# Counting router picks with TensorE products, storing B by quarters of tokens, and loading exp's and log's table behind each SiLU pair

## The chip, the cores and the metric

The kernel runs on one core of one Trainium2 chip. The metric is the device time of one execution in microseconds (us). A core has five engines with queues of their own: PE (TensorE, matrix products; its weight loads are shown as PEld), DVE (VectorE), ACT (ScalarE), POOL (GpSimd) and SP (SyncE, which here only issues DMAs). An engine works through its queue in order; engines wait for each other by semaphores. PE reads operands from SBUF and writes to PSUM, which has 8 banks of 512 float32 values for each of 128 partitions.

## What is computed

The input is 4 sequences of 2048 tokens, each of 256 float32 values (8192 tokens). Two layers follow each other. The change lies in the second one:

```python
x = x + attn1(layernorm(x))        # a selective scan
x = x + moe(layernorm(x))          # two groups of 32 experts, each token picks 2 of each group

# attn1, over 512 channels (d_inner) and 16 states:
x_ssm, res = split(x @ W_in.T)
x_ssm = silu(conv1d(x_ssm) + b_conv)
B  = (x_ssm @ W_x.T)[..., 16:]                # 16 values for each token
dt = softplus(x_ssm @ W_dt.T + b_dt)
h  = exp(dt * A) * h + dt * B * x_ssm         # for every token in order
y  = h.sum(-1) + D * x_ssm
out = (y * silu(res)) @ W_out.T

# moe, for each group: the tokens are sorted by expert
scores = softmax(x2 @ router_w); weights, experts = top_k(scores, 2)
ys = (silu(xs @ wg) * (xs @ wu)) @ wd         # rows xs sorted by expert
```

## The kernel before

The first layer ends at about 2,500 us of the span. The second layer's scan works on 16 chunks of 512 tokens (`layer1_phase`). A chunk has 64 steps, one for each of 4 blocks of 128 channels and 16 states; loop `scans` (L1410 on) issues one step after another. For a step, ACT computes exp(dt * A) into one of three PSUM banks (L1451), POOL multiplies dt * x by B's row, two steps in one instruction (L1444, into a ring of 6), DVE runs the recurrence over 512 tokens (L1462), and PE turns the result and adds it up over states in PSUM (L1478, ring of 8).

Between steps the loop advances other work, written as generators that yield, in several streams at fixed rates per step: `main(c+1)` prepares the next chunk (W_in's products, convolution, SiLU, gates, B), `sizes(c+1)` computes dt, and `after_scan(c-1)` finishes the chunk before (W_out, router, places of the tokens). So the order of instructions on each engine is fixed when the program is built. A few steps before a chunk's end (its last block's state 3) the loop drains the streams until B of the next chunk is stored (`"stored"`), so that work comes in one piece there.

**B.** `main` makes B as 16 partitions by 512 tokens with 4 products (weights `W_B[:, e, :]`, 16 columns wide), ACT copies it out of PSUM (L1200), one DMA writes it to DRAM (L1202), and `fetch_rows` reads it back onto all partitions (L1404) in four DMAs. Semaphore `s_bout` counts the store; SP waits for it before the first fetch, ACT before `tmp` is used again.

**Tables.** ACT's functions come in table sets. SiLU's set lacks exp, so every SiLU pair (L1169, L1189) is preceded by a table load, and the next exp by another (L1451); before `sizes` the kernel asks for the set with exp and log (L1246).

**Picks.** `router` makes one-hot rows of the picks and sums them over the two slots into `chosen` (L1586, 128 tokens x 4 tiles x 64 experts). `after_scan` then keeps `ahead`: a copy of the sum so far (L1315) and four additions, one for each tile of 128 tokens (L1318). PE makes each pick's rank from them: `tri` times `chosen` (earlier tokens of the tile), `ones` times `ahead` (earlier tiles), and the expert's first row. DVE then selects the ranks at the picks (L1360) and sums them (L1365) into the row numbers by which POOL's indirect DMAs (L1390) write the tokens to `sorted_rows`. PE work of the background uses three PSUM banks in turn (`G.claim`).

Of the kernel before, what the change touches and what calls it, by code (L numbers as in the profile page):

```python
# [5 lines left out]
P = 128  # L6
# [961 lines left out]
def layer1_phase(nc, psum, consts, I, L, sems, Z, route_of, x_in, x_out):  # L968
# [7 lines left out]
    with ExitStack() as st, ExitStack() as early:  # L976
# [13 lines left out]
        W_B = soon("W_B", [P, EB, N])  # L990
# [9 lines left out]
        B = tmp[0:N, 1, :]  # L1000
# [83 lines left out]
        def opening():  # L1084

            sp.after(*dead)
            loaded = load(nc, s_load, [(W_in[:, :, :], I["c_W_in"]), (col_pack[:, :, :], I["c_cols"]), (W_B[:, :, :], I["c_W_B"]), (W_dt[:, :, :], I["c_W_dt"])])
# [32 lines left out]
        def main(c):  # L1120
# [20 lines left out]
            def inner(e0):  # L1141
# [25 lines left out]
                for e, i, bank, m in held:  # L1167
                    act.after(m, *scanned)
                    m_xs[e] = G.freed[i] = act.mark(nc.scalar.activation(xs_[:, e, :], bank, ACT.Silu, bias=b_conv[:, e, :]))  # L1169

# [7 lines left out]
            def gates(t0):  # L1178
# [8 lines left out]
                for t, i, bank, m in held:  # L1187
                    act.after(m, *y_marks)
                    m_gate[t] = G.freed[i] = act.mark(nc.scalar.activation(gate_[:, t, :], bank, ACT.Silu))  # L1189
                m_done["xT free", c] = m  # L1190
# [4 lines left out]
            m = pe.mark(matmuls(nc, bank[0:N, :], [(W_B[:, e, :], xs_[:, e, :]) for e in range(EB)]))  # L1195
# [4 lines left out]
            m = G.freed[i] = act.mark(nc.scalar.copy(B, bank[0:N, :]))  # L1200
            sp.after(m)
            nc.sync.dma_start(b_rows[slot], B).then_inc(s_bout, 16)  # L1202
# [5 lines left out]
        def sizes(c, gap=GAP):  # L1208
# [6 lines left out]
            def step_size(e):  # L1215
# [9 lines left out]
                if e == 1:  # L1225
                    act.engine.wait_ge(s_bout, c * 16 + 16)
# [19 lines left out]
            nc.scalar.preload_act_table_set("natural_log_exp_and_others")  # L1246
# [14 lines left out]
        def after_scan(c):  # L1261
# [47 lines left out]
            chosen = R["chosen"][:, :, :].rearrange("p (t g) e -> p t (g e)", t=TL)  # L1309
# [12 lines left out]
            pe.after(m)  # L1322
# [12 lines left out]
            if c == NCH - 1:  # L1335
# [63 lines left out]
        def fetch_rows(c, k, m):  # L1399

            if k == 0:
                sp.engine.wait_ge(s_bout, c * 16 + 16)
# [114 lines left out]
        R = router_buffers(nc, st, "c", GR, EX, TOP)  # L1517
        gate.append(sb("gate1", [P, TL, E]))
# [8 lines left out]
        dve.mark(nc.vector.memset(route.ahead[:, TL, :], 0.0))  # L1527
# [61 lines left out]
def router_buffers(nc, st, name, groups, experts, top):  # L1589
    rows = 4 * groups  # L1590
    shapes = {"peak": [P, rows], "total": [P, rows], "prob": [P, rows, experts], "best": [P, rows, 8], "index_f": [P, rows, top],
              "onehot": [P, rows, top, experts], "chosen": [P, rows, experts]}
# [31 lines left out]
class Route:  # L1624
# [3 lines left out]
    def __init__(self, nc, st, tokens, sorted_rows):  # L1628
# [11 lines left out]
        self.ahead = sb("ahead", [P, 5, Z.ne])  # L1640
# [3 lines left out]
def sorted_experts_phase(nc, psum, consts, I, L, sems, route, x_in, results, out):  # L1644
# [8 lines left out]
    weights, ones, before, ident = route.weights, route.ones, route.ahead[:, TL, :], consts["ident"]  # L1653
# [473 lines left out]
```

## Time and profile before

| | |
|---|---|
| median of 3 runs | 4891.07 us (4889.92 to 4895.48) |
| the profiled execution's own time | 4895.12 us |
| its span (first to last instruction) | 4893.3 us |
| busy over the span: PE, DVE, POOL, ACT | 4312.8, 3747.4, 3038.0, 2534.9 us |
| mean granted TensorE clock | 0.953 |

The span is the part of the time in which the trace shows instructions. A row of busy times by windows gives the stretch, its length, then busy time (and number of instructions) of PE, PEld, DVE, ACT and POOL, the granted clock, the DMA share and GB/s. A row of a group by line gives busy time and mean ns of one, then the idle time ahead. A row of waits gives the total, the count and the longest. A busy share is a mean over the three parts of the program (first layer, scan, experts), which have different limits. A row of a timeline gives start and duration, engine, line, operation, written and read names, and how many like instructions were merged; a bracket gives the idle time ahead of it and what ended that. PE's float32 product shows as two records.

### The profile page before, as it was taken

To read this page: it belongs to the slowest core of one execution; us is meant where nothing else is said; L and a number is where in the kernel's file an instruction comes from. 1 tells how busy PE (TensorE), PEld (TensorE's weight loads), DVE (VectorE), ACT (ScalarE), POOL (GpSimd) and SP (SyncE) were. 2 spreads that over 40 slices of the span, in tenths; PEclk is the share of its full clock that TensorE was granted. 3 is DMA by queue.
4 is the path that set the end of the run, shared out by engine and by line. 5 is a ranking of instruction groups with operands and counts; after the bars stand their busy time and mean duration, and the time that the engine had idled before them with its cause. 6 is when DMAs were issued, how large, how long until landed. Compare 5 with 4: busy or idle time off the path is not lost. (4 is left out here: it accounts for less than half of the span.)

```text
span 4893.3 us, 58342 instructions
## 1 busy us (share of the span) xinstructions
PE 4312.8 (88%) x18862; PEld 2819.8 (58%) x18862; DVE 3747.4 (77%) x5980; ACT 2534.9 (52%) x4881; POOL 3038.0 (62%) x1970
## 2 busy tenths in 40 slices
PE   5689999999999999998989899888988988499993
PEld 1345555555556555565655555555555555378883
DVE  6887778778778877775059988888988898545676
ACT  1244334434433433433468777777777777145552
POOL 3455555556555555553157888888888888555552
PEclk7899999999999999999999999999999999599997
DMA  4233332333333233332112211111222111496787
GB/s 145 80 106 108 105 99 92 110 99 113 103 109 96 95 110 97 106 110 98 39 64 81 74 69 71 67 70 69 91 78 74 69 67 67 156 246 208 254 285 279
DMA packets 302510, 545.46 MB, mean 111 GB/s; under 512 B 30593, under 2 KB 146561, under 8 KB 293249
## 3 DMA queue, kind: packets, MB, share of 16 engines
q1 hardware_dynamic: 274560, 466.08, 29.7%
q0 software_dynamic: 27648, 75.67, 4.3%
q8 instruction: 153, 2.51, 0.2%
q14 instruction: 149, 1.21, 0.1%
HBM read 422.71 MB, written 118.92 MB: 111 GB/s over the span
## 5 line engine op out<-in xcount | busy, mean ns | idle before, releaser
L1444 POOL TENSOR_TENSOR c_dbx<-c_dtx,c_Brep 128x1024 f32<-128x1024 f32 x512 | 1201.6, 2363 | 198.9 <-DVE c_hs L1462 100.5
L876 POOL TENSOR_TENSOR a_kv<-a_rk,a_kv 128x512 f32<-128x512 f32 x512 | 805.3, 1584 | 409.4 <-DMA a_kv<-v_rows 409.0
L1462 DVE TENSOR_TENSOR_SCAN c_hs<-psum,c_carry,c_dbx 128x512 f32<-128x512 f32 x768 | 937.3, 1266 | 122.1 <-ACT psum L1451 72.0
L885 DVE TENSOR_TENSOR_SCAN a_S<-a_decay,a_carry,a_kv 128x513 f32<-128x513 f32 x512 | 795.8, 1554 | 185.9 <-POOL a_kv L876 93.9
L1451 ACT ACTIVATE psum<-c_dt,c_cols 128x512 f32<-128x512 f32 x1024 | 697.1, 688 | 368.2 <-DVE c_hs L1462 363.4
L802 POOL TENSOR_TENSOR a_hid_e<-a_hid_e,a_g_rep 128x512 f32<-128x512 f32 x256 | 389.0, 1521 | 767.1 <-ACT a_hid_e L791 562.9
L1478 PEld LDWEIGHTS psum<-ident,c_hs 128*128 128x128 f32 x4096 | 491.6, 145 | 393.5 <-DVE c_hs L1462 216.0
L1478 PE MATMUL psum<-ident,c_hs 128*128 128x128 f32 x4096 | 616.2, 284 | 108.3 <-DVE c_hs L1462 105.0
L891 DVE TENSOR_TENSOR a_prod<-a_rk,a_S 128x512 f32<-128x512 f32 x512 | 546.9, 1068 | 70.9 <-PE psum L907 70.8
L783 PE MATMUL psum<-a_W_down,a_hid_e 128*128 128x256 f32 x2304 | 549.5, 384 | 53.9 <-POOL a_hid_e L802 29.7
L207 PE MATMUL psum<-a_xT,a_W_up 128*128 128x512 f32 x1152 | 560.7, 617 | 14.7 <-ACT a_hid_e L791 14.6
L783 PEld LDWEIGHTS psum<-a_W_down,a_hid_e 128*128 128x128 f32 x2304 | 435.8, 192 | 218.6 <-issue 81.0
L1845 POOL DMA_INDIRECT results<-d_ys,d_to_row x320 | 310.5, 970 | 236.8 <-DVE d_to_row L1945 181.2
L207 PEld LDWEIGHTS psum<-a_xT,a_W_up 128*128 128x128 f32 x1152 | 218.0, 195 | 253.3 <-issue 207.1
L791 ACT ACTIVATE a_hid_e<-psum 128x512 f32<-128x512 f32 x288 | 171.2, 595 | 339.2 <-PE psum L207 338.3
L1462 DVE TENSOR_TENSOR_SCAN c_hs<-psum,c_dbx 128x512 f32<-128x512 f32 x256 | 296.9, 1207 | 57.5 <-ACT psum L1451 21.8
L1932 PE MATMUL psum<-d_w,d_xT 128*128 x1280 | 331.9, 382 | 0.3 <-ACT d_xT L1920 0.3
L1390 POOL DMA_INDIRECT sorted_rows<-route_xn,route_to_row x256 | 261.7, 1022 | 92.0 <-issue 45.8
L1219 PE MATMUL psum<-c_xs,c_W_dt 128*128 128x512 f32 x512 | 267.2, 604 | 1.0 <-ACT c_xT L1061 0.7
L1160 PE MATMUL psum<-c_pre,c_taps 128*128 128x512 f32 x512 | 243.7, 598 | 10.9 <-ACT c_yT L1061 9.2
L207 PE MATMUL psum<-a_xT,a_w 128*128 128x256 f32 x1024 | 239.8, 382 | 12.0 <-ACT a_decay L475 8.9
L658 PE MATMUL psum<-a_w,a_hid_f 128*128 128x256 f32 x1024 | 244.4, 382 | 5.1 <-DVE a_xb L674 3.4
(266 smaller groups left out, 6829.4 us busy)
## 6 DMA issues: line engine op xcount, KB each, us to landing
a_kv<-v_rows SPq DMA_DIRECT2D x512, 256.0 KB
a_g_rep<-g_rows SPq DMA_DIRECT2D x256, 256.0 KB, 3.9
c_Brep<-b_rows SPq DMA_DIRECT2D x64, 1024.0 KB, 4.7
d_xs<-sorted_rows SPq DMA_DIRECT2D x320, 128.5 KB
d_w<-results SPq DMA_DIRECT2D x64, 512.0 KB, 11.4
d_w<-in_d_experts SPq DMA_DIRECT2D x32, 768.0 KB, 9.4
sorted_rows<-d_zeros SPq DMA_DIRECT2D x66, 128.5 KB, 6.8
a_xa<-in_L_attn_x SPq DMA_DIRECT2D x16, 512.0 KB, 4.6
```

Of the source, the lines that this page charges most:

```text
L207: last = nc.tensor.matmul(out, lhsT, rhs, start=(n == 0), stop=(n == len(pairs) - 1))
L783: m_down = nc.tensor.matmul(banks[t // 2][1][:, (t % 2) * D:(t % 2 + 1) * D], hid_e[:, r, t * P:(t + 1) * P], W_down[:, q, :], start=(q == ...
L802: hid[e - 1] = m_done["gate used", n] = pool.mark(nc.gpsimd.tensor_tensor(hid_e[:, r, :], hid_e[:, r, :], g_rep[:, n % NG, :], ALU.mult))
L876: m_kv[g] = pool.mark(nc.gpsimd.tensor_tensor(kv[:, g % NV, 1:C + 1], rk[slot][:, 1, hb, :], kv[:, g % NV, 1:C + 1], ALU.mult))
L885: m_scan[q] = dve.mark(nc.vector.tensor_tensor_scan(S[:, q % NS, :], decay[cq % 2][:, hb, :], kv[:, q % NV, :], carry[:, sq_:sq_ + 1], ALU ...
L891: m_prod[q] = dve.mark(nc.vector.tensor_tensor(prod[:, q % NP, :], rk[cq % 2][:, 0, sq_ // DK, :], S[:, q % NS, 0:C], ALU.mult))
L1444: m_dbx[g] = m_dbx[g + 1] = pool.mark(nc.gpsimd.tensor_tensor(dbx[:, r:r + 2, :], dtx[slot][:, e, :].unsqueeze(1).broadcast_to([P, 2, C]), ...
L1451: m_da[g] = act.mark(nc.scalar.activation(psum[:, DA + g % ND, :], dt[slot][:, e, :], ACT.Exp, scale=A[:, e, n:n + 1]))
L1462: m_scan[q] = dve.mark(nc.vector.tensor_tensor_scan(hs[:, q % NR, :], psum[:, DA + q % ND, :], dbx[:, q % NX, :], first, ALU.mult, ALU.add))
L1478: last = nc.tensor.matmul(psum[:, YB + e % 2, t * P:(t + 1) * P], hs[:, q % NR, t * P:(t + 1) * P], ident[:, :], is_transpose=True, start= ...
L1845: nc.gpsimd.indirect_dma_start(out=results[j // NT], in_=ys[:, j % NY, :], in_offset=None, out_offset=bass.IndirectOffsetOnAxis(ap=to_row[ ...
L1932: m = nc.tensor.matmul(bank[:, 0:2 * P], xT[:, q % N3, kb * P:(kb + 1) * P], w[:, bass.ds(at_w[q] + kb * 2 * P, 2 * P)], start=(kb == 0), ...
```

## The change

Three things change in the second layer. Picks: `chosen` now lies in `route.picked` (slots 1 to 4 of 6), the copy and the four additions are gone, PE adds the counts of earlier tiles by products of `ones` with each tile of picks and with the count of all earlier chunks, and one DVE sum over five slots makes the new count. B: it is computed as four quarters of 128 tokens on 32 partitions each (16 products; the upper 16 rows of a quarter are not used), copied as 128 x 128, and stored by four DMAs. Tables: the set with exp and log is asked for behind each SiLU pair, and before `sizes` only for the first chunk.

```diff
-        W_B = soon("W_B", [P, EB, N])
+        W_B = soon("W_B", [P, (EB + 1) * N])
-        B = tmp[0:N, 1, :]
+        B = tmp[:, 1, 0:P]
+        B_DMAS = TL
...
                     m_xs[e] = G.freed[i] = act.mark(nc.scalar.activation(xs_[:, e, :], bank, ACT.Silu, bias=b_conv[:, e, :]))
+                nc.scalar.preload_act_table_set("natural_log_exp_and_others")
...
                     m_gate[t] = G.freed[i] = act.mark(nc.scalar.activation(gate_[:, t, :], bank, ACT.Silu))
+                nc.scalar.preload_act_table_set("natural_log_exp_and_others")
...
             pe.after(*m_xs.values())
-            m = pe.mark(matmuls(nc, bank[0:N, :], [(W_B[:, e, :], xs_[:, e, :]) for e in range(EB)]))
+            for e in range(EB):
+                for t in range(TL):
+                    m = nc.tensor.matmul(bank[2 * N * t:2 * N * (t + 1), 0:P], W_B[:, e * N:(e + 2) * N], xs_[:, e, t * P:(t + 1) * P],
+                                         start=(e == 0), stop=(e == EB - 1), skip_group_check=True)
+            m = pe.mark(m)
...
-            m = G.freed[i] = act.mark(nc.scalar.copy(B, bank[0:N, :]))
+            m = G.freed[i] = act.mark(nc.scalar.copy(B, bank[:, 0:P]))
             sp.after(m)
-            nc.sync.dma_start(b_rows[slot], B).then_inc(s_bout, 16)
+            for t in range(TL):
+                nc.sync.dma_start(b_rows[slot][:, t * P:(t + 1) * P], B[2 * N * t:2 * N * t + N, :]).then_inc(s_bout, 16)
...
-            nc.scalar.preload_act_table_set("natural_log_exp_and_others")
+            if c == 0:
+                nc.scalar.preload_act_table_set("natural_log_exp_and_others")
...
-            ahead = route.ahead
-            dve.after(m, m_done.get("ahead"))
-            m = dve.mark(nc.vector.tensor_copy(ahead[:, 0, :], ahead[:, TL, :]))
-            for t in range(TL):
-                dve.after(m)
-                m = dve.mark(nc.vector.tensor_tensor(ahead[:, t + 1, :], ahead[:, t, :], chosen[:, t, :], ALU.add))
-            m_done["ahead"] = m
...
+            at_front, at_next = (TL + 1, 0) if c % 2 == 0 else (0, TL + 1)
+            all_picked = route.picked[:, min(at_front, 1):max(at_front + 1, TL + 1), :]
+            picked, in_front = route.picked[:, 1:TL + 1, :], route.picked[:, at_front, :]
             if c == NCH - 1:
-                m_all = pe.mark(matmuls(nc, counts[:, 0:NE], [(ones[:, :], ahead[:, TL, :])]))
-            pairs = [(tri[:, :], R["chosen"][:, :, :].rearrange("p r e -> p (r e)")), (ones[:, :], ahead[:, 0:TL, :].rearrange("p t e -> p (t e)"))]
+                m_all = pe.mark(matmuls(nc, counts[:, 0:NE], [(ones[:, :], all_picked[:, t, :]) for t in range(TL + 1)]))
+            nc.tensor.matmul(ranks, tri[:, :], picked, start=True, stop=False, skip_group_check=True)
+            for t in range(TL - 1):
+                nc.tensor.matmul(ranks[:, (t + 1) * NE:], ones[:, :], picked[:, t, :].unsqueeze(1).broadcast_to([P, TL - 1 - t, NE]),
+                                 start=False, stop=False, skip_group_check=True)
             if c < NCH - 1:
-                pairs.append((ones[0:1, :], route.room[0:1, :].unsqueeze(1).broadcast_to([1, TL, NE])))
-            m_rank = m_done["yT free", c] = pe.mark(matmuls(nc, ranks, pairs))
+                nc.tensor.matmul(ranks, ones[0:1, :], route.room[0:1, :].unsqueeze(1).broadcast_to([1, TL, NE]), start=False, stop=False, skip_group_check=True)
+            m_rank = m_done["yT free", c] = pe.mark(nc.tensor.matmul(ranks, ones[:, :], in_front.unsqueeze(1).broadcast_to([P, TL, NE]),
+                                                                     start=False, stop=True, skip_group_check=True))
             yield from pause(LAG)
             dve.after(m_rank)
+            if c == NCH - 1:
+                dve.after(m_all)
+            m_done["counted"] = dve.mark(nc.vector.tensor_reduce(route.picked[:, at_next, :], all_picked[:, :, :].rearrange("p t n -> p n t"), AX, ALU.add))
```

`W_B` gets 16 more columns, loaded by one more DMA at the opening of the second layer, so that a weight block of 32 columns exists for the last channel block too; the two waits on `s_bout` count four DMAs for each chunk.

## Rows read from the trace of the kernel before

**Rows 1.** Busy time by windows: opening, scan, one chunk, eight us

```profile
2380.00:2420.00 40.00, 38.30 (x122) 19.30 (x121) 5.34 (x29) 20.42 (x28) 1.50 (x2) 1.00 0.12 35
...
2500.00:4220.00 1720.00, 1519.02 (x7480) 983.10 (x7481) 1525.19 (x2076) 1288.31 (x2229) 1480.78 (x834) 0.97 0.20 70
...
2988.19:3098.05 109.86, 98.17 (x479) 63.17 (x479) 97.42 (x136) 83.08 (x144) 95.66 (x56) 0.97 0.20 73
...
2988.00:2996.00 8.00, 8.00 (x40) 5.24 (x40) 7.73 (x13) 7.72 (x10) 5.60 (x3) 1.00 0.58 230
```

**Rows 2.** Waits of DVE over ten chunks, 2988.19 to 4076.48 us

```profile
DVE c_hs L1462 <- ACT psum L1451: 61.7, 46, 3.6
```

**Rows 3.** Groups by line on DVE over the same ten chunks

```profile
L1315 DVE COPY route_ahead<-route_ahead 128x64 f32<-128x64 f32 x10 | 18.5, 1847 | 0.3
...
L1318 DVE TENSOR_TENSOR route_ahead<-route_ahead,c_chosen 128x64 f32<-128x64 f32 x40 | 9.0, 225 | 1.4
...
L1586 DVE TENSOR_REDUCE c_chosen<-c_onehot 128x256 f32<-128x512 f32 x10 | 6.7, 670 | 0.0
...
L1553 DVE TENSOR_REDUCE c_peak<-psum 128x8 f32<-128x256 f32 x10 | 4.0, 398 | 0.0
```

**Rows 4.** Timeline of DVE behind a chunk's pick sum

```profile
2988.26 0.68 DVE L1586 TENSOR_REDUCE c_chosen<-c_onehot 128x256 f32<-128x512 f32 x1
2988.97 2.34 DVE L1315 COPY route_ahead<-route_ahead 128x64 f32<-128x64 f32 x1
2991.35 1.01 DVE L1318 TENSOR_TENSOR route_ahead<-route_ahead,c_chosen 128x64 f32<-128x64 f32 x4
2992.27 2.33 DVE L1462 TENSOR_TENSOR_SCAN c_hs<-psum,c_dbx 128x512 f32<-128x512 f32 x2
...
2997.45 0.67 DVE L1488 TENSOR_TENSOR c_gate<-psum,c_gate 128x512 f32<-128x512 f32 x1
2998.03 0.68 DVE L1360 TENSOR_TENSOR c_at_pick<-c_onehot,psum 128x512 f32<-128x512 f32 x1
```

**Rows 5.** Timeline of POOL around the same place

```profile
2986.57 4.67 POOL L1444 TENSOR_TENSOR c_dbx<-c_dtx,c_Brep 128x1024 f32<-128x1024 f32 x2
2993.57 2.36 POOL L1444 TENSOR_TENSOR c_dbx<-c_dtx,c_Brep 128x1024 f32<-128x1024 f32 x1 [2.32 <-DVE c_hs L1462]
...
3009.77 2.36 POOL L1444 TENSOR_TENSOR c_dbx<-c_dtx,c_Brep 128x1024 f32<-128x1024 f32 x1 [3.47 <-DVE c_dtx L1241]
```

**Rows 6.** Timeline of ACT around the same place

```profile
2983.90 1.08 ACT L1189 ACTIVATE c_gate<-psum 128x512 f32<-128x512 f32 x2
2988.19 0.58 ACT L1200 COPY c_tmp<-psum 16x512 f32<-16x512 f32 x1 [3.21 <-PE psum L207]
2988.78 1.28 ACT L1451 ACT_TABLE_LOAD   x1
2990.08 1.91 ACT L1451 ACTIVATE psum<-c_dt,c_cols 128x512 f32<-128x512 f32 x3
...
2996.53 1.28 ACT L1246 ACT_TABLE_LOAD   x1
```

**Rows 7.** Timeline of PE around the same place

```profile
2984.55 3.61 PE L207 MATMUL psum<-c_xs,c_W_B 128*16 128x512 f32 x8 [1.26 <-ACT c_gate L1189]
...
2995.84 1.12 PE L1219 MATMUL psum<-c_xs,c_W_dt 128*128 128x512 f32 x2
```

**Rows 8.** First layer, products and weight loads of 32 columns

```profile
1010.18 1.06 PE L907 MATMUL psum<-a_prod,a_to_value 128*32 128x512 f32 x8
...
1010.18 0.16 PEld L907 LDWEIGHTS psum<-a_prod,a_to_value 128*32 128x32 f32 x8 [0.33 <-issue]
```

**Rows 9.** Timeline of the last chunk's ranks

```profile
4239.96 1.00 DVE L1318 TENSOR_TENSOR route_ahead<-route_ahead,c_chosen 128x64 f32<-128x64 f32 x4
4241.01 0.69 PE L207 MATMUL psum<-route_ahead,route_ones 128*128 128x64 f32 x2 [7.28 <-DVE route_ahead L1318]
...
4243.55 0.23 DVE L1337 TENSOR_SCALAR c_over<-psum 128x64 f32<-128x64 f32 x1 [2.60 <-PE psum L207]
```

More of the change, by code:

```diff
@@ L989, in layer1_phase @@
         W_in, W_dt = soon("W_in", [P, KB, 2 * E]), soon("W_dt", [P, EB, E])
-        W_B = soon("W_B", [P, EB, N])
+        W_B = soon("W_B", [P, (EB + 1) * N])
+        B_by_block = W_B[:, 0:EB * N].rearrange("p (e n) -> p e n", e=EB)
         col_pack = soon("cols", [P, EB, N + KC + 3])
@@ L1086, in opening @@
             sp.after(*dead)
-            loaded = load(nc, s_load, [(W_in[:, :, :], I["c_W_in"]), (col_pack[:, :, :], I["c_cols"]), (W_B[:, :, :], I["c_W_B"]), (W_dt[:, :, :], I["c_W_dt"])])
+            loaded = load(nc, s_load, [(W_in[:, :, :], I["c_W_in"]), (col_pack[:, :, :], I["c_cols"]), (B_by_block, I["c_W_B"]), (W_B[:, EB * N:], I["c_W_B"][:, 0, :]), (W_dt[:, :, :], I["c_W_dt"])])
             wait_stored(sp.engine, 2)
@@ L1225, in step_size @@
                 if e == 1:
-                    act.engine.wait_ge(s_bout, c * 16 + 16)
+                    act.engine.wait_ge(s_bout, (c + 1) * B_DMAS * 16)
                 act.mark(nc.scalar.activation(tmp[:, e % 2, :], bank, ACT.Abs, bias=b_dt[:, e, :]))
@@ L1308, in after_scan @@
             m = yield from router(nc, L, G, yT, W_router, R, iota, weights, GR, EX, TOP, LAG)
-            chosen = R["chosen"][:, :, :].rearrange("p (t g) e -> p t (g e)", t=TL)
             dve.after(m_xn)
@@ L1321, in after_scan @@
             i, bank = yield from G.claim(pe)
-            pe.after(m)
+            pe.after(m, m_done.get("counted"))
             ranks = bank[:, 0:TL * NE]
+            at_front, at_next = (TL + 1, 0) if c % 2 == 0 else (0, TL + 1)
+            all_picked = route.picked[:, min(at_front, 1):max(at_front + 1, TL + 1), :]
+            picked, in_front = route.picked[:, 1:TL + 1, :], route.picked[:, at_front, :]
             if c == NCH - 1:
                 j, counts = yield from G.claim(pe)
-                m_all = pe.mark(matmuls(nc, counts[:, 0:NE], [(ones[:, :], ahead[:, TL, :])]))
@@ L1401, in fetch_rows @@
             if k == 0:
-                sp.engine.wait_ge(s_bout, c * 16 + 16)
+                sp.engine.wait_ge(s_bout, (c + 1) * B_DMAS * 16)
             sp.after(m)
@@ L1517, in layer1_phase @@
         R = router_buffers(nc, st, "c", GR, EX, TOP)
+        R["chosen"] = route.picked[:, 1:TL + 1, :].rearrange("p t (g e) -> p (t g) e", g=GR)
         gate.append(sb("gate1", [P, TL, E]))
@@ L1526, in layer1_phase @@
                                         (tri[:, :], I["tri"]), (token_row[:, :], I["token_row"]), (route.room[:, :], I["d_room"])])
-        dve.mark(nc.vector.memset(route.ahead[:, TL, :], 0.0))
+        dve.mark(nc.vector.memset(route.picked[:, TL + 1, :], 0.0))
         dve.mark(nc.vector.memset(ones[:, :], 1.0))
@@ L1591, in router_buffers @@
     shapes = {"peak": [P, rows], "total": [P, rows], "prob": [P, rows, experts], "best": [P, rows, 8], "index_f": [P, rows, top],
-              "onehot": [P, rows, top, experts], "chosen": [P, rows, experts]}
+              "onehot": [P, rows, top, experts]}
     R = {n: st.enter_context(nc.sbuf_tensor(f"{name}_{n}", s, F32)) for n, s in shapes.items()}
@@ L1639, in __init__ @@
         self.to_row = sb("to_row", [P, 2, 4, Z.picks], mybir.dt.int32)
-        self.ahead = sb("ahead", [P, 5, Z.ne])
+        self.picked = sb("picked", [P, 6, Z.ne])
         self.tri, self.ones = sb("tri", [P, P]), sb("ones", [P, P])
@@ L1652, in sorted_experts_phase @@
     WE = (KB + 1) * 2 * P
-    weights, ones, before, ident = route.weights, route.ones, route.ahead[:, TL, :], consts["ident"]
+    weights, ones, before, ident = route.weights, route.ones, route.picked[:, TL + 1, :], consts["ident"]
     NX, NY, N3, NID, AHEAD = 8, 6, 4, 16, 6
```

## The prediction

> **What bounds the kernel now.** I read the busy times by windows first, then DVE's waits and its groups by line over ten like chunks, and then, engine by engine, the timeline of one chunk's place that all three edits touch. All edits lie in the scan, 1,720 of 4,893 us. There DVE is busy for 1,525 us, POOL for 1,481, PE for 1,519 and ACT for 1,288 [rows 1]. No engine leads by much, so the busy shares alone don't say what a saving is worth; it has to be read from the place.
>
> The place is the last dozen steps of a chunk, where the streams are drained until B is stored. Times are those of the chunk that starts at 2988.19 (the time of its copy of B). On DVE the pick sum (L1586) ends at 2988.94, then come the copy (2.34 us) and the four additions (1.01), and only at 2992.27 the next scan steps [rows 4]. DVE has no idle gap from there to the selection of the ranks at 2998.03. POOL and ACT wait for DVE there: POOL's next product starts after 2.32 us of idling that a scan ends, and later it waits 3.47 us for dt * x, also DVE's [rows 5]. So DVE sets the pace from the pick sum on. DVE is held up by ACT too, 61.7 us in ten chunks [rows 2], at other places as well.
>
> The copy moves 64 values for each partition, yet takes 1,847 ns in the mean of ten, and an addition of the same size 225 [rows 3]. In the chunk shown it ends at 2991.31, just behind the end of POOL's two products (2986.57 + 4.67 = 2991.24) [rows 4, 5]. I read this as DVE's copy being kept out of SBUF until POOL's instruction ends. A sum (L1586) beside the same POOL work takes its usual 0.68 us [rows 4, 5], so I expect no such wait of the new sum.
>
> **Part 1, picks.** Removed, for each chunk: the copy 1.85, the additions 0.90, and their gaps (0.3 + 1.4) / 10 = 0.17, in sum 2.92 us of DVE [rows 3]. Added: one sum over five slots, 320 values. Sums of 256 and 512 values take 398 and 670 ns [rows 3]; in between, 0.47. Its strided read is like that of L1586, which is the slower of the two. Net 2.45 us for each chunk; the bounds are 2.3 (0.67 for the sum) and 2.5 (0.40). The sum waits for the ranks of PE, as the selection behind it does already; behind it are that selection and the scans.
>
> PE gets longer: 640 columns of counts and earlier chunks instead of 256. B's eight records of 512 columns take 3.61 us [rows 7], some 0.45 each, so 384 more columns, each in two records, cost 0.68, and with short products about 0.75. This matters, since PE runs without a gap from 2988 to 2996 (8.00 of 8.00 us) [rows 1], through the ranks, which end at 2995.84 [rows 7].
>
> **Part 2, B.** On PE, 8 records of 512 columns become 32 of 128. In one row after another that is the same 3.5 us. But each quarter goes to 32 partitions of its own, and the first layer has this form: 8 records of 512 columns into four groups of 32 columns take 1.06 us [rows 8], not 3.61 as B's eight [rows 7]. Four run abreast. A record of 128 columns takes 0.45 / 4 = 0.11, so B takes 32 / 4 x 0.11 = 0.9, with starting and ending some 1.2 us: 2.4 less in each chunk. The bounds are 0.9 and 3.6.
>
> The Trainium skill, page "TensorE: Matmul & The Clock Gate", section "The mechanism", says that weight loads overlap running products only where the row group differs; here all share one. By it each of the eight rounds would wait for its loads too; four loads of the first layer's eight (0.16 us together) are 0.08, B would take about 1.8, and the sum below would lose some 2 us, since ranks would come late in some chunks. In the first layer all eight loads, those of the second half too, are over within 0.16 us while the first products run [rows 8], against that rule, so I keep 1.2.
>
> ACT's copy of B shrinks from 512 to 128 values for each partition. The nearest rows are the copy itself, 0.58, and 0 [rows 6]; in proportion with a fixed part, about 0.28. Four DMAs instead of one cost SP issue time and land a little later one by one; the copy comes 1.5 us earlier or more. B is first used when POOL starts the next chunk at 3009.77 [rows 5], some 20 us later, and that cover hides it. Were it gone, the price would be 1 to 2 us for each chunk. The upper 16 rows of each quarter and the extra load of weights lie in the same instructions and in the opening, at nothing.
>
> **Part 3, tables.** Today ACT waits 3.21 us idle for B, copies it, loads exp's table (1.28) and only then runs three exps, from 2990.08 [rows 6]. With the load behind the SiLU pair (2983.90 + 1.08 = 2984.98) it lies inside that idle time. The load ahead of `sizes` at 2996.53 [rows 6] goes too. So ACT has 2 x 1.28 + 0.3 = 2.9 us less on its path. Behind the other SiLU pairs an exp follows at once, and the load only changes its name. I price this part at nothing by itself: ACT's exps are ahead of DVE today, at 2990.7 against 2992.27. But it is needed as a cover: with B's products over at about 2985.75, ACT loads until 2986.3 and copies until 2986.6, and the first exp is there before DVE's pick sum ends.
>
> **Do ACT and PE follow?** New order in this chunk: DVE goes on with the scan at 2988.97, 3.30 us earlier, and would reach the end of the gate product at 2998.12 - 3.30 = 2994.8 [rows 4]. PE's chain without a gap moves by 2.4 - 0.75 = 1.65: ranks at 2995.84 - 1.65 = 2994.2 [rows 7]. Ready in time, by half a microsecond, in a chunk whose copy waited long (2.34 us against 1.85 in the mean); where it waited less, DVE gains less and there is more room. POOL has 2.32 us of slack first and 3.47 later [rows 5]. So the full 2.45 should reach the time, and since POOL, PE and ACT all wait for DVE behind this place, the whole chunk moves with it.
>
> **Sum.** 15 chunks are routed inside the scan: 15 x 2.45 = 36.8 us less. The last chunk's ranks come behind the scan with nothing to hide them. There PE takes 4243.55 - 4241.01 = 2.54 us for 64 + 256 + 256 columns [rows 9], 4.4 ns a column; the new 320 + 256 + 192 + 128 + 64 + 256 = 1,216 columns take 5.4. That is 2.8 more, plus the sum (0.47), less the additions (1.00): +2.3, bounds 0 and 3. The opening, where the first chunk is prepared under the first layer's end, gets up to five more table loads (6.4 us of ACT) because gelu's set is in use there; ACT is busy 20.4 of 40 us and PE 38.3 [rows 1], and B gives PE 2.4 back. I take 0, bounds -2.4 and +6.4. Total -34.5. The profiled execution's own time is 4,895.1, 4 us above the median of 4,891.1 over the runs; from the median this gives 4,857, from the profiled one 4,861.
>
> **Rivals.**
> *B's small products don't run abreast.* Then B is ready as late as now, PE's chain ends at 2995.84 + 0.75 = 2996.6, the new sum follows, and the selection starts at 2997.2 instead of 2998.03. In chunks where the copy waited less, nothing is left: gains of 0 to 0.8, and with the last chunk's +2.3 about 4,888. For it: weights are reloaded for every small product. Against: [rows 8].
> *Slower.* The small products run one after another and each pays as much again as its columns, for its load: 32 x 0.22 = 7.0 us, 3.4 more than now. The gapless chain then brings the ranks at 2996.6 + 3.4 = 3000.0 and the selection at 3000.6, 2.6 later than now: 15 x 2.6 + 2 = +41, 4,932. It decides once B takes more than 4.4 us. Beside it, the Trainium skill's page "TensorEngine Tiling (Array Packing)", section "Key Properties", says that changing the tiling drains the engine, which happens twice in a chunk; in the first layer's case the loads idle 0.33 us before [rows 8].
> *DVE's time is given back to POOL.* If POOL led the chunk's middle by its own count (95.7 of 109.9 us [rows 1]), a DVE that is early would wait there: 4,891. Against: POOL's waits for DVE behind the place, 5.8 us [rows 5].
> *ACT's 2.9 us show as well.* ACT causes 6.2 us of DVE's idle time in each chunk [rows 2]; if one load of 1.28 were among it, 15 x 1.28 = 19 more: 4,838. Against: ACT is ahead at this place [rows 4, 6].
>
> **How the numbers follow.** The forecast 0.75, with its own range 4,847 to 4,874: the per-chunk bounds, loads that don't overlap, the last chunk's and the opening's bounds. Not abreast 0.08, given back to POOL 0.05, slower 0.06, ACT's too 0.06. The range 4,842 to 4,880 holds the forecast, part of ACT's case and cases between it and the not-abreast one. A change under 0.2% (9.8 us) is about what a measurement of this kernel can't tell from none. Faster 0.82, the same 0.11, slower 0.07.
>
> **What would show it.** B's 32 records on PE should last about 1.1 us, the copy of B come within 2.5 us of the gate pair with no table load behind it, and the table loads for each chunk fall from 9 to 8. Behind L1586 a scan step should start within 0.1 us, and the new sum take about 0.47 whatever POOL does. DVE should not wait for PE ahead of it. Chunk lengths should fall from about 109 to 106.5. The prediction is wrong if DVE idles ahead of the new sum (ranks late), if the chunk's later waits of DVE grow by what the place gave, or if B's products last over 3 us.

## The result, and the profile after

| | before | after |
|---|---|---|
| median of 6 runs each, taken side by side | 4893.27 us (4886.36 to 4896.42) | 4860.99 us (4859.31 to 4870.63) |
| span of the profiled execution | 4893.3 us | 4859.5 us |

The ratio after/before, taken over all runs, is 0.9939, with a 95% interval of 0.9929 to 0.9950: 30 us less by the ratio and 32 by the medians, where 34.5 were forecast.

**Chunks.** Each of the 16 chunks has one pick sum, the DVE instruction that sums the one-hot picks. Busy time by windows, after: the opening, the same ten chunks, the same one chunk (each from its copy of B to the next), and the stretch of the scan.

```profile
2380.00:2420.00 40.00, 36.57 (x147) 19.60 (x145) 5.34 (x29) 25.79 (x33) 1.22 (x1) 1.00 0.11 35
2978.35:4044.49 1066.14, 946.76 (x5081) 630.13 (x5080) 944.69 (x1303) 815.29 (x1429) 942.44 (x541) 0.99 0.21 75
2978.35:3085.44 107.09, 95.10 (x509) 63.68 (x508) 94.79 (x133) 81.36 (x144) 95.57 (x56) 0.98 0.21 76
```

The ten chunks took 4076.48 - 2988.19 = 1088.29 us before [rows 2] and take 1066.14 now: 2.2 us less for each. DVE's busy time in the chunk shown fell by 97.42 - 94.79 = 2.63 us and POOL's stayed [rows 1].

**DVE at the place.** Timeline of DVE behind the same chunk's pick sum, after (L1599 is the pick sum, L1474 the scan, L1346 the new sum):

```profile
2980.33 0.68 DVE L1599 TENSOR_REDUCE route_picked<-c_onehot 128x256 f32<-128x512 f32 x1
2980.93 2.32 DVE L1474 TENSOR_TENSOR_SCAN c_hs<-psum,c_dbx 128x512 f32<-128x512 f32 x2
...
2986.10 0.67 DVE L1500 TENSOR_TENSOR c_gate<-psum,c_gate 128x512 f32<-128x512 f32 x1
2986.68 0.72 DVE L1346 TENSOR_REDUCE route_picked<-route_picked 128x64 f32<-128x320 f32 x1
2987.31 0.68 DVE L1372 TENSOR_TENSOR c_at_pick<-c_onehot,psum 128x512 f32<-128x512 f32 x1
```

The scan follows the pick sum without a gap, where the copy and the additions lay [rows 4]. From the pick sum's start to the selection of the ranks it was 9.77 us (2988.26 to 2998.03), and is 6.98.

**ACT and PE at the place.** Timelines after: ACT (gate pair, table load, copy of B, exps), then PE (B's products, the last of the ranks).

```profile
2975.95 1.09 ACT L1192 ACTIVATE c_gate<-psum 128x512 f32<-128x512 f32 x2
2977.06 1.28 ACT L1193 ACT_TABLE_LOAD   x1
2978.35 0.27 ACT L1208 COPY c_tmp<-psum 128x128 f32<-128x128 f32 x1
2978.51 1.31 ACT L1463 ACTIVATE psum<-c_dt,c_cols 128x512 f32<-128x512 f32 x2
```

```profile
2976.60 1.08 PE L1201 MATMUL psum<-c_xs,c_W_B 128*32 128x128 f32 x32 [1.26 <-ACT c_gate L1192]
...
2985.66 0.70 PE L1340 MATMUL psum<-route_picked,route_ones 128*128 128x256 f32 x2
```

B's 32 records take 1.08 us, against 3.61 [rows 7]. ACT has no idle gap ahead of the copy of B, against 3.21 us [rows 6], and the load lies where the gap was. B's products are over at 2977.68 and the copy starts at 2978.35, so now the load holds the copy and not B.

**The new sum, and what DVE waits for.** Groups by line on DVE, 2500 to 4200 us, after; then DVE's waits in that stretch (total, count, longest).

```profile
L1346 DVE TENSOR_REDUCE route_picked<-route_picked 128x64 f32<-128x320 f32 x15 | 10.7, 713 | 3.0 <-PE psum L1340 3.0
```

```profile
DVE c_hs L1474 <- ACT psum L1463: 90.6, 68, 3.6
...
DVE route_picked L1346 <- PE psum L1340: 3.0, 3, 1.2
```

The new sum takes 0.71 us, not 0.47, and in three chunks of 15 it waits for the ranks, 3.0 us together.

**Where the time went.** All starts of the pick sum and of the cast that ends a chunk's places, before and then after (min/median/max in ns, then first and last start):

```profile
L1586 DVE TENSOR_REDUCE c_chosen<-c_onehot x16: 665/670/687, 2672.9 to 4239.0; 128x256 f32<-128x512 f32 x16
...
L1368 DVE CAST route_to_row<-c_place x16: 146/149/1419, 2683.1 to 4248.2; 128x16 int32<-128x16 f32 x16
```

```profile
L1599 DVE TENSOR_REDUCE route_picked<-c_onehot x16: 669/674/690, 2671.8 to 4205.3; 128x256 f32<-128x512 f32 x16
...
L1380 DVE CAST route_to_row<-c_place x16: 143/148/1421, 2682.3 to 4216.6; 128x16 int32<-128x16 f32 x16
```

Up to the first pick sum: 2671.8 - 2672.9 = -1.1. From the first to the last: (4205.3 - 2671.8) - (4239.0 - 2672.9) = 1533.5 - 1566.1 = -32.6. From the last pick sum to the last cast: 11.3 - 9.2 = +2.1. The rest of the program, in which nothing was edited: -2.2 in these two executions. In sum -33.8, the difference of the spans.

How far two executions of the same chunks differ can be read from the kernel with six more sums (below), whose edit comes behind the last pick sum:

```profile
L1608 DVE TENSOR_REDUCE route_picked<-c_onehot x16: 666/674/690, 2673.5 to 4208.7; 128x256 f32<-128x512 f32 x16
```

That is 1535.2 us from the first to the last, 1.7 more than the 1533.5 above. A difference of that size between two traces shows nothing.

The last chunk's ranks, after, PE and then DVE:

```profile
4206.03 2.40 PE L207 MATMUL psum<-route_picked,route_ones 128*128 128x64 f32 x10 [6.01 <-DVE route_picked L1599]
```

```profile
4211.35 0.69 DVE L1346 TENSOR_REDUCE route_picked<-route_picked 128x64 f32<-128x320 f32 x1 [5.38 <-PE psum L1340]
```

From the first count product to the sum it is 4211.35 - 4206.03 = 5.32 us, against 2.54 [rows 9].

### The profile page after: what moved, and what is told of

It is laid out like the page before. It is cut to its first block and busy times, and to the rows that moved or that the text cites. A ratio compares the mean times of both kernels' runs of the same rounds, so it can differ in the third digit from the quotient of the medians.

```text
span 4859.5 us, 59293 instructions
## 1 busy us (share of the span) xinstructions
PE 4278.9 (88%) x19350; PEld 2834.2 (58%) x19350; DVE 3722.3 (77%) x5916; ACT 2516.5 (52%) x4871; POOL 3037.6 (63%) x1970
## 5 line engine op out<-in xcount | busy, mean ns | idle before, releaser
L1474 DVE TENSOR_TENSOR_SCAN c_hs<-psum,c_carry,c_dbx 128x512 f32<-128x512 f32 x768 | 937.4, 1266 | 120.6 <-ACT psum L1463 68.0
L1474 DVE TENSOR_TENSOR_SCAN c_hs<-psum,c_dbx 128x512 f32<-128x512 f32 x256 | 296.8, 1206 | 56.7 <-ACT psum L1463 22.6
```

Of the source, the lines that this page charges most:

```text
L1474: m_scan[q] = dve.mark(nc.vector.tensor_tensor_scan(hs[:, q % NR, :], psum[:, DA + q % ND, :], dbx[:, q % NX, :], first, ALU.mult, ALU.add))
```

## The experiments

Each kernel's time stands beside runs of the kernel before on the same chip. The ratio is taken over all runs; it isn't the quotient of the two medians and differs from it by up to 0.0008 (4 us).

| kernel | median us | before, same chip | ratio (95%) |
|---|---|---|---|
| picks alone | 4893.83 | 4893.02 | 0.9999 (0.9991 to 1.0008) |
| B alone | 4886.93 | 4893.02 | 0.9990 (0.9982 to 0.9999) |
| tables alone | 4892.20 | 4893.02 | 0.9999 (0.9990 to 1.0008) |
| B and tables | 4891.42 | 4893.02 | 0.9993 (0.9985 to 1.0002) |
| picks and tables | 4893.16 | 4892.56 | 1.0002 (0.9993 to 1.0011) |
| picks and B | 4860.06 | 4892.56 | 0.9926 (0.9912 to 0.9939) |
| count by ACT | 4857.03 | 4892.56 | 0.9922 (0.9908 to 0.9935) |
| sum twice | 4875.12 | 4892.56 | 0.9962 (0.9948 to 0.9975) |
| copy twice, in before | 4897.47 | 4891.19 | 1.0010 (1.0000 to 1.0019) |
| no copy, in before | 4890.34 (one run) | 4891.19 | |
| no copy, B and tables | 4888.36 | 4891.19 | 0.9991 (0.9982 to 1.0000) |
| sums of six forms, in after | 4866.02 (one run) | 4891.28 (one run) | |

### Picks alone (e1_picks_only)

The kernel before with the picks part of the diff:

```diff
-            m = dve.mark(nc.vector.tensor_copy(ahead[:, 0, :], ahead[:, TL, :]))
-            for t in range(TL):
...
+            for t in range(TL - 1):
+                nc.tensor.matmul(ranks[:, (t + 1) * NE:], ones[:, :], picked[:, t, :].unsqueeze(1).broadcast_to([P, TL - 1 - t, NE]),
+                                 start=False, stop=False, skip_group_check=True)
...
+            m_done["counted"] = dve.mark(nc.vector.tensor_reduce(route.picked[:, at_next, :], all_picked[:, :, :].rearrange("p t n -> p n t"), AX, ALU.add))
```

> Only the picks edit; B and the tables as before. Theory (DVE sets the pace at this place, B and the tables are the cover): the exps are ready at 2990.7 and PE's gapless chain brings the ranks 0.75 later than before, so most of DVE's saving turns into waiting: 0 to 0.5 us gained for each chunk, with the last chunk's +2.1 a time of 0 to 6 us under before (ratio 0.9988 to 1.0004). DVE idles ahead of the new sum in most chunks. Rival (the edit pays by itself): 30 us under before (0.994).

The time stays (0.9999), though DVE's copy and additions are gone. Timeline of the place with picks alone, DVE and then ACT:

```profile
2986.78 0.67 DVE L1590 TENSOR_REDUCE route_picked<-c_onehot 128x256 f32<-128x512 f32 x1
2989.33 2.34 DVE L1465 TENSOR_TENSOR_SCAN c_hs<-psum,c_dbx 128x512 f32<-128x512 f32 x2 [1.88 <-ACT psum L1454]
```

```profile
2986.72 0.57 ACT L1201 COPY c_tmp<-psum 16x512 f32<-16x512 f32 x1 [3.21 <-PE psum L207]
2987.31 1.28 ACT L1454 ACT_TABLE_LOAD   x1
2988.61 1.91 ACT L1454 ACTIVATE psum<-c_dt,c_cols 128x512 f32<-128x512 f32 x3
```

DVE is free at 2987.45 and waits 1.88 us for an exp. ACT can't give it sooner: it stands 3.21 us idle for B's products, then copies B and loads the table. Waits of DVE from 2500 to 4200 us, before and then with picks alone:

```profile
DVE c_hs L1462 <- ACT psum L1451: 93.8, 68, 3.6
```

```profile
DVE c_hs L1465 <- ACT psum L1454: 121.3, 85, 3.6
...
DVE route_picked L1337 <- PE psum L1331: 4.6, 4, 1.8
```

The waits for ACT's exps grow by 121.3 - 93.8 = 27.5 us over 15 chunks, 1.8 for each, and those for the ranks by 4.6: together 32.1, about the 32.6 that the chunks lost in the whole change. So part 1's gain exists only with B early.

### B alone, tables alone, B and tables (e2_b_only, e3_tables_only, e6_b_and_tables)

B alone, the part of the diff that makes the difference:

```diff
-            m = pe.mark(matmuls(nc, bank[0:N, :], [(W_B[:, e, :], xs_[:, e, :]) for e in range(EB)]))
+            for e in range(EB):
+                for t in range(TL):
+                    m = nc.tensor.matmul(bank[2 * N * t:2 * N * (t + 1), 0:P], W_B[:, e * N:(e + 2) * N], xs_[:, e, t * P:(t + 1) * P],
+                                         start=(e == 0), stop=(e == EB - 1), skip_group_check=True)
```

> Only B by quarters. Theory: DVE is busy from the pick sum to the selection, so earlier exps and a PE that is 2.5 us shorter change nothing: 0 to 5 us under before (0.999 to 1.0). Rival (the drained piece on PE and ACT sets the pace): 15 x 1.5 to 2.4, so 22 to 36 us under before (0.993 to 0.9955).

Tables alone, with the first of these lines behind each SiLU pair and the others before `sizes`:

```diff
+                nc.scalar.preload_act_table_set("natural_log_exp_and_others")
...
-            nc.scalar.preload_act_table_set("natural_log_exp_and_others")
+            if c == 0:
+                nc.scalar.preload_act_table_set("natural_log_exp_and_others")
```

> Only the table loads moved and one dropped. Theory: within 3 us of before (0.9994 to 1.0006), since the exps are ahead of DVE at this place; the opening gets its five more loads here too, which may cost 0 to 6. Rival (ACT's 2.6 us for each chunk lie on the path): 15 x 1.3 or more, 20 us under before (0.996).

The third kernel has both edits.

> B and tables without the picks. Theory: as each alone, 0 to 6 us under before (0.9988 to 1.0); the cover without what it covers. Rival (PE and ACT set the pace): nearly the whole 32 us (0.9935 to 0.995).

None of them moves the time by 0.2%. B alone is 0.9990 with an upper bound of 0.9999, so a few microseconds may be real. In its profiled execution the pick sums run from 2667.7 to 4232.1: 1564.4 us, 1.7 less than before, and the first comes 5.2 us earlier. With B and tables the first comes at 2674.2 and the stretch is 1564.3, with tables alone 1564.2. All three are 1.7 to 1.9 us under before, about what two executions of the same chunks differ by. So faster products of B and a free ACT are worth about 0.1 us a chunk or nothing while DVE still has its copy. This is what the reading "DVE sets the pace" asks for.

### Picks and tables, picks and B (e5_picks_and_tables, e4_picks_and_b)

The whole change with its part on B taken back:

```diff
-            for e in range(EB):
-                for t in range(TL):
...
+            m = pe.mark(matmuls(nc, bank[0:N, :], [(W_B[:, e, :], xs_[:, e, :]) for e in range(EB)]))
```

> Picks and tables, B as before. Theory: PE's chain brings the ranks 0.75 later than before and the new sum follows, so of 2.2 us for each chunk 0 to 0.7 is left: 0 to 8 us under before (0.9984 to 1.0), with DVE idle ahead of the new sum. Rival (B's form does not matter, only that the exps are early): 25 us or more under before (0.995 or less).

Nothing is left of the gain (1.0002). Waits of DVE, 2500 to 4200 us:

```profile
DVE c_hs L1468 <- ACT psum L1457: 101.4, 83, 3.6
...
DVE route_picked L1340 <- PE psum L1334: 21.8, 14, 3.3
```

Now ACT's waits grow by 7.6 only, but the ranks are late in 14 chunks of 15, for 21.8 us. PE's gapless chain, with B's products at their old length and the new counts behind them, ends too late. This is the rival "not abreast" built on purpose.

The change with its part on tables taken back: no load asked for behind the SiLU pairs, and one before every `sizes`, as before.

```diff
-                nc.scalar.preload_act_table_set("natural_log_exp_and_others")
...
+            nc.scalar.preload_act_table_set("natural_log_exp_and_others")
```

> Picks and B, tables as before. Theory: B's copy comes at about 2986 in the chunk shown before, exp's table is loaded behind it by 2987.4, the first exp is there before the pick sum ends: the whole change's time within 3 us (0.9935 to 0.9945). Rival (the table load must be hidden too): 1.28 us for each chunk less gained, 13 to 19 us above the change (0.997).

The gain is all there (0.9926). ACT's timeline at the same place, then DVE's pick sum, show why tables don't matter:

```profile
2977.46 0.27 ACT L1206 COPY c_tmp<-psum 128x128 f32<-128x128 f32 x1 [0.71 <-PE psum L1199]
2977.74 1.28 ACT L1460 ACT_TABLE_LOAD   x1
2979.04 1.91 ACT L1460 ACTIVATE psum<-c_dt,c_cols 128x512 f32<-128x512 f32 x3
...
2980.03 0.67 DVE L1596 TENSOR_REDUCE route_picked<-c_onehot 128x256 f32<-128x512 f32 x1
```

With B early, copy and load are over at 2979.02, and the first of the three exps (1.91 / 3 = 0.64) is there at 2979.7. DVE's pick sum ends at 2980.03 + 0.67 = 2980.70 in that execution. The load behind the copy is hidden by DVE itself.

### The sum twice (e9_sum_twice)

The change, with its sum over slots run twice:

```diff
-            m_done["counted"] = dve.mark(nc.vector.tensor_reduce(route.picked[:, at_next, :], all_picked[:, :, :].rearrange("p t n -> p n t"), AX, ALU.add))
+            for _ in range(2):
+                dve.after(m_done.get("counted"))
+                m_done["counted"] = dve.mark(nc.vector.tensor_reduce(route.picked[:, at_next, :], all_picked[:, :, :].rearrange("p t n -> p n t"), AX, ALU.add))
```

> The change with its sum over five slots done twice. Theory (DVE sets the pace): 0.72 us more in each of about 15 chunks and the last one, 8 to 12 us over the change (ratio 0.9955 to 0.9965). Rival (DVE has slack at this place once the change is made): within 2 us of the change (0.9935 to 0.9943).

The sum as a group on DVE and DVE's wait for exps, 2500 to 4200 us, then the pick sums:

```profile
L1348 DVE TENSOR_REDUCE route_picked<-route_picked 128x64 f32<-128x320 f32 x30 | 21.4, 714 | 4.7 <-PE psum L1340 4.2
...
DVE c_hs L1476 <- ACT psum L1465: 97.2, 75, 3.6
...
L1601 DVE TENSOR_REDUCE route_picked<-c_onehot x16: 667/674/691, 2668.1 to 4213.8; 128x256 f32<-128x512 f32 x16
```

The ratio rises from 0.9939 to 0.9962, 0.0023 x 4,892 = 11 us, with intervals that just touch. Against the nearest kernel of the same chip, picks and B, it is 15 us, and there the intervals lie apart. From the first to the last pick sum it is 1545.7 us, 12.2 more than in the change. Fifteen more sums of 0.71 are 10.7. So a microsecond more of DVE at this place costs about a microsecond of the time, in the changed kernel as well.

### The count made by ACT (e8_count_by_act)

The change, with the sum over slots taken from DVE: PE adds the counts behind the selection, and ACT copies one row of 64 values.

```diff
-            m_done["counted"] = dve.mark(nc.vector.tensor_reduce(route.picked[:, at_next, :], all_picked[:, :, :].rearrange("p t n -> p n t"), AX, ALU.add))
...
+            if c < NCH - 1:
+                yield
+                counts = bank[:, TL * NE:TL * NE + NE]
+                pe.after(m_picked)
+                m_all = pe.mark(matmuls(nc, counts, [(ones[:, :], all_picked[:, t, :]) for t in range(TL + 1)]))
+                yield from pause(LAG)
+            act.after(m_all, m_picked)
+            m_done["counted"] = G.freed[i] = act.mark(nc.scalar.copy(route.picked[0:1, at_next, :], counts[0:1, 0:NE]))
```

`m_picked` marks the selection; both end slots start at zero.

> The change, but the new count is made by five products of ones with 64 columns behind the selection, and ACT copies one row of it to SBUF; DVE's sum over five slots is gone. Theory (DVE sets the pace at this place): 15 x 0.71 = 10 us under the change, the last chunk 0.7 too: 4,848 to 4,853 where before is 4,893 (ratio 0.991 to 0.9925). Rival (something else leads once the change is made): the change's time, 0.9935 to 0.9945; a PSUM bank that is held a few steps longer may also cost some us.

It is the fastest kernel of the study at 4,857.03, 3 us under picks and B on the same chip. Its ratio of 0.9922 would fit the theory, but its time lies outside the theory's 4,848 to 4,853, and its interval overlaps the change's. From the first to the last pick sum it is 4202.0 - 2671.1 = 1530.9 us, 2.6 less than in the change, where two executions differ by 1.7. So the 10.7 us of the sum aren't gained; a few may be. DVE's waits, 2500 to 4200 us:

```profile
DVE c_hs L1479 <- ACT psum L1468: 97.7, 75, 5.6
...
DVE c_at_pick L1369 <- PE psum L1340: 8.9, 6, 3.8
```

The selection now waits 8.9 us for the ranks, where in the change the sum waited 3.0: in part the sum may have covered PE. The wait for exps is 97.7 us instead of 90.6, but with the sum twice it is 97.2, so its growth can't be put down to the missing sum. The kernel also has more work on PE (the added products take 18.4 us over the 15 chunks) and on ACT (the copies, 3.0 us). How much of the lost gain is theirs, and how much PE and ACT would have held up DVE without them, isn't separated. Adding to DVE here costs its full length; that taking from it gains its full length isn't shown.

### Copy twice, and no copy (e7_copy_twice, e10_no_copy, e12_no_copy_b_tables)

Is the copy's 1.85 us its own, or a wait? The kernel before, with the copy run twice:

```diff
-            m = dve.mark(nc.vector.tensor_copy(ahead[:, 0, :], ahead[:, TL, :]))
+            for _ in range(2):
+                m = dve.mark(nc.vector.tensor_copy(ahead[:, 0, :], ahead[:, TL, :]))
+                dve.after(m)
```

> The kernel before with its copy of the counts done twice in a row. Theory (the copy itself is short and waits for POOL's running product): the second copy finds POOL idle and takes about 0.2 us, mean of the copies near 1.0, time within 5 us of before (ratio 0.999 to 1.001). Rival (the copy is slow in itself): both take 1.85, 28 us more (1.0057).

Groups on DVE, 2500 to 4200 us, before and then with the copy twice:

```profile
L1315 DVE COPY route_ahead<-route_ahead 128x64 f32<-128x64 f32 x15 | 25.3, 1684 | 0.4
...
L1318 DVE TENSOR_TENSOR route_ahead<-route_ahead,c_chosen 128x64 f32<-128x64 f32 x60 | 16.3, 271 | 2.1
```

```profile
L1316 DVE COPY route_ahead<-route_ahead 128x64 f32<-128x64 f32 x30 | 27.9, 930 | 1.0
```

Fifteen more copies add 27.9 - 25.3 = 2.6 us, 0.17 each. The rest of the 1.68 is a wait that a second copy doesn't meet again. Those 2.6 us are 0.05% of the time, which lies within the measured interval (0 to 0.19% more); the 28 us of the rival would be 0.57%. The trace of the kernel before shows the wait chunk by chunk. Shortest, median and longest copy:

```profile
L1315 DVE COPY route_ahead<-route_ahead x16: 183/1858/2432, 2673.6 to 4239.7; 128x64 f32<-128x64 f32 x16
```

Thirteen of the 16 copies take 1.2 to 2.4 us, and each of them ends 0.06 or 0.07 us behind the end of one of POOL's products. One starts 0.05 us before such an end and takes 0.18. In the first and the last chunk POOL runs no product there, and the copy takes 0.19 and 0.20.

The kernel before without the copy: the counts lie in a ring of 8 slots, and a chunk's fourth addition writes the first slot of the next half. To make room, some small buffers share space.

```diff
-            m = dve.mark(nc.vector.tensor_copy(ahead[:, 0, :], ahead[:, TL, :]))
+            own, other = c % 2 * TL, (c + 1) % 2 * TL
             for t in range(TL):
                 dve.after(m)
-                m = dve.mark(nc.vector.tensor_tensor(ahead[:, t + 1, :], ahead[:, t, :], chosen[:, t, :], ALU.add))
+                to = own + t + 1 if t < TL - 1 else other
+                m = dve.mark(nc.vector.tensor_tensor(ahead[:, to, :], ahead[:, own + t, :], chosen[:, t, :], ALU.add))
```

> The kernel before without its copy: the counts lie in a ring of eight slots, the fourth addition writes the first slot of the next chunk's half. Theory A (whatever DVE does next with two operands from SBUF waits for POOL's product): the first of the four additions takes near 2 us, the mean of the additions rises from 0.225 to about 0.65. Theory B (only copies wait): additions stay at 0.225.

The same with B's and the tables' parts, so that ACT and PE can follow:

> As the run without the copy, with B by quarters and the moved table loads too, so that exps and ranks are early. Theory A: the wait only moves to the first addition, 0 to 6 us under before (0.9988 to 1.0). Theory B: DVE saves 1.85 for each chunk, about 27 us under before (0.9945), nearly the whole change without its products and its sum.

Both stay within 0.2% of before. The additions of the second, as a group from 2500 to 4200 us and in one chunk, then POOL at that place:

```profile
L1329 DVE TENSOR_TENSOR route_ahead<-route_ahead,c_chosen 128x64 f32<-128x64 f32 x60 | 38.5, 642 | 2.0
...
2989.11 3.15 DVE L1329 TENSOR_TENSOR route_ahead<-route_ahead,c_chosen 128x64 f32<-128x64 f32 x4
```

```profile
2986.72 4.67 POOL L1455 TENSOR_TENSOR c_dbx<-c_dtx,c_Brep 128x1024 f32<-128x1024 f32 x2
```

The copy is gone, and the additions take 38.5 us instead of 16.3 (39.0 without B and tables): of the copy's 25.3 us, 22.2 came back. In the chunk shown POOL's pair ends at 2991.39 and the four additions at 2992.26, 0.87 behind it, the time of four free ones [rows 3]. In 13 of the 15 chunks the first addition waits in the copy's place (1.4 to 2.5 us) and ends 0.09 or 0.10 us behind a product's end, the others take 0.22; in one the fourth waits, and in one none. So it is not the copy that had to go, but every DVE instruction that POOL can hold up.

The Trainium skill, page "SBUF — State Buffer", section "Who interferes with whom", says that a DVE copy in its faster modes, and a DVE instruction with two inputs in SBUF, share ports with GpSimd, while a tensor_reduce never contends on this chip. These rows agree: the copy (1.68 us against 0.17) and the addition wait, the sum over slots takes 0.69 to 0.72 in all 16 chunks, in 14 of them beside a running product of POOL's.

### Sums of six forms (e11_sum_forms)

The change, with six sums behind the last chunk's cast, into a scratch buffer:

```diff
+            if c == NCH - 1:
+                dve.after(dve.mark(nc.vector.tensor_reduce(dst[:, 0:64], src[:, 0:320].rearrange("p (n t) -> p n t", t=5), AX, ALU.add)))
+                dve.after(dve.mark(nc.vector.tensor_reduce(dst[:, 0:64], src[:, 0:320].rearrange("p (t n) -> p n t", t=5), AX, ALU.add)))
...
+                dve.after(dve.mark(nc.vector.tensor_reduce(dst[:, 0:64], src[:, 0:512].rearrange("p (t n) -> p n t", t=8), AX, ALU.add)))
```

> The changed kernel with six sums added on VectorE behind the last chunk's cast, each on a line of its own, into a scratch buffer: 320 elements into 64, read in one run and read 64 apart; 512 into 256, read in one run and read 256 apart; 320 into 8 in one run; 512 into 64 read 64 apart. The question is why the changed kernel's sum over slots takes 0.71 us and not the predicted 0.47. Theory: the distance between the elements that are summed costs, so of each pair the one read apart is longer: about 0.47 against 0.71 for 320 into 64, 0.67 against 0.9 or more for 512 into 256. Rival: each output has a price of its own whatever the order of reading, so both forms of 320 into 64 take 0.71, and 320 into 8 takes far less, about 0.45. The program is longer by about 4 us, in the last chunk alone.

Timeline of DVE, the six in their order:

```profile
4220.62 0.49 DVE L1384 TENSOR_REDUCE c_prob<-c_onehot 128x64 f32<-128x320 f32 x1
4221.14 0.69 DVE L1385 TENSOR_REDUCE c_prob<-c_onehot 128x64 f32<-128x320 f32 x1
4221.87 0.69 DVE L1386 TENSOR_REDUCE c_prob<-c_onehot 128x256 f32<-128x512 f32 x1
4222.59 0.69 DVE L1387 TENSOR_REDUCE c_prob<-c_onehot 128x256 f32<-128x512 f32 x1
4223.32 0.49 DVE L1388 TENSOR_REDUCE c_prob<-c_onehot 128x8 f32<-128x320 f32 x1
4223.84 1.01 DVE L1389 TENSOR_REDUCE c_prob<-c_onehot 128x64 f32<-128x512 f32 x1
```

The rival falls: 64 outputs and 8 outputs from 320 values read in one run both take 0.49. Read 64 apart, the same 320 values take 0.69. The theory holds there, and fails for the pairs: 256 apart they cost no more than side by side (0.69 both). By differences, 192 values more cost (0.69 - 0.49) / 192 = 1.04 ns each in one run, and (1.01 - 0.69) / 192 = 1.67 ns each in fives and eights read 64 apart. Whether the distance or the number of values in a sum divides the two stays open. With the slots side by side the sum would take about 0.2 us less, an estimate of 15 x 0.2 = 3 us; that layout would make other instructions read or write apart, and wasn't tried.

## Why the prediction came out right, point by point

**DVE sets the pace at the place.** Shown for the kernel before. DVE's gain without the others' readiness is worth nothing (picks alone), theirs without DVE's next to nothing (B and tables, 1.8 us over the chunks). In the changed kernel a second sum costs about the time that it takes, but PE is hardly ahead of DVE there any more (see below).

**The copy's length is POOL's.** Shown, by the ends of the copies, by the copy twice and by the kernels without it. The prediction treated the copy's 1.85 and the additions' 0.90 as separate terms. Removed together they are additive; the copy alone gives nothing, as the next instruction with two SBUF inputs waits in its place.

**Net 2.45 us a chunk.** Too high; here a term was mis-sized. The copy, the additions and their gaps were 25.3 + 16.3 + 0.4 + 2.1 = 44.1 us over 15 chunks, 2.94 for each: the prediction's 2.92 holds, in part by luck. Over the 15 chunks the copy is 1.68 and not 1.85, since it met no product in one and hardly one in another; the additions are 1.09 for a chunk and not 0.90. The new sum was put at 0.47, by the number of its inputs between two others, with bounds 0.40 to 0.67; it takes 0.71, outside them. The failing step was that a read 64 apart of five values was taken to be like the pick sum's, which adds pairs. That POOL wouldn't hold up the sum was right. This leaves 2.92 - 0.71 = 2.21. The pick sums say 32.6 / 15 = 2.17.

**B runs abreast.** 1.08 us against the predicted 1.2. Had it not, all would be lost: picks and tables show the rival (1.0002; 4,893 against the 4,888 worked out for it). The 32 weight loads and the products, after:

```profile
2976.60 0.81 PEld L1201 LDWEIGHTS psum<-c_xs,c_W_B 128*32 128x32 f32 x32 [1.50 <-ACT c_gate L1192]
```

All 32 loads lie within the products' 1.08 us, at 1.08 / 8 = 0.13 us a round. The rule of the Trainium skill that was weighed there ("TensorE: Matmul & The Clock Gate", "The mechanism"), by which B would take 1.8, doesn't hold for this form.

**Do ACT and PE follow?** ACT does: its part in DVE's waits over the ten chunks went from 61.7 [rows 2] to 60.3:

```profile
DVE c_hs L1474 <- ACT psum L1463: 60.3, 46, 3.6
```

PE just does. It was late in three chunks of 15, for 3.0 us, and DVE idle ahead of the new sum was one of the prediction's own signs of being wrong. "By half a microsecond" was too much: in the chunk shown the ranks end at 2986.36, 0.32 ahead of the sum. The rest of that sentence, that there is more room where the copy waited less, fails. In the next chunk, whose copy had taken 1.41 us, the last of the ranks on PE is this, 0.08 us ahead of the sum at 3093.52:

```profile
3092.74 0.70 PE L1340 MATMUL psum<-route_picked,route_ones 128*128 128x256 f32 x2
```

In nine chunks of 15, the three late ones among them, the sum starts within 0.08 us of the ranks' end (the profile models where PE's products end). With the count made by ACT, the selection waits in six.

**Tables.** Priced at nothing, and nothing it is: picks and B alone give 0.9926. There are eight loads for each chunk instead of nine, as predicted. From 2300 to 4300 us, after, four lines (L1171, L1172, L1192, L1193) have 32 loads each, 128 for 16 chunks; one of them, as a group:

```profile
L1172 ACT ACT_TABLE_LOAD x32 | 41.1, 1283 | 0.6
```

But the text beside it, that the part "is needed as a cover", is wrong: with B's products over early, load and exp still end 1.0 us ahead of the pick sum. The prediction had only worked out the times with the loads moved.

**Last chunk and opening.** +2.1 against +2.3: PE's stretch grew by 5.32 - 2.54 = 2.8, as predicted, and the sum takes 0.69 in place of the additions' 1.00. The last chunk's copy, 0.20, went too; the prediction's sum had left it out. The opening gave -1.1 against 0; ACT's busy time in its 40 us grew by 25.79 - 20.42 = 5.4, about four of the loads, and didn't show in the time. In the traces of picks alone, B alone, B and tables, picks and B, and the change, the first pick sum starts between 2667.7 and 2674.6, in no order of the edits, so 1 us there can't be told from none.

**The sum.** -1.1 - 32.6 + 2.1 = -31.6, against -34.5. Fifteen sums of 0.24 more than forecast are 3.6 and the waits for the ranks 3.0, which together is more than the difference. The spans differ by 33.8, which lies nearer to the forecast; that is the luck of the 2.2 us in the rest, where nothing was edited.

## What to carry to other kernels

A saving on the engine that sets the pace is worth its microseconds only as far as the next engines are ready: work out for each of them when it is done at that place, and move what holds it up in the same change, as B's products here. Ask of an instruction that takes several times its like whether it works or waits; if it waits for another engine, removing it alone hands the wait to the next instruction of the same kind. Price a new instruction by a row of its own form, how its reads are laid out too, not by its number of values.

## What the runs showed of the hardware that had not been expected

The wait behind POOL moves from the copy to an addition of 64 values with both inputs in SBUF, at almost its full size (22.2 of 25.3 us). A sum of 320 values costs 0.49 or 0.69 us by the layout of its reads alone, and a sum of 512 takes 0.69 in pairs and 1.01 in eights read 64 apart. A table load of 1.28 us is followed by the next ACT instruction within 0.02 us at every place shown here, so that a load inside an idle gap is free.
